# Moving the preparation of row chunks 3, 4 and 5 across the boundary between the attention stage and the feed-forward loop

## The diff under test

Five lists of step numbers change, and one branch that they make unnecessary goes. Nothing is computed otherwise.

```diff
-    STATS_AT, ROOT_AT, CENTRE_AT, SCALE_AT = (10, 12, 14, 17), (11, 13, 15, 19), (12, 14, 16, 19), (13, 15, 17)
+    STATS_AT, ROOT_AT, CENTRE_AT, SCALE_AT = (10, 12, 14, 16), (11, 13, 15, 17), (12, 14, 16, 17), (13, 15, 17, 19)
     EARLY = len(STATS_AT)
-    LATE_STATS_AT, LATE_SCALE_AT = (2, 4), (1, 3, 5)
+    LATE_STATS_AT, LATE_SCALE_AT = (1, 3), (3, 5)
@@ in vector.before(s)
             if s in LATE_SCALE_AT:
-                c = EARLY - 1 + LATE_SCALE_AT.index(s)
-                if c < EARLY:
-                    dve.wait_ge(centred[0], c + 1)
-                else:
-                    dve.wait_ge(centred[1], c - EARLY + 1)
+                c = EARLY + LATE_SCALE_AT.index(s)
+                dve.wait_ge(centred[1], c - EARLY + 1)
                 first_scale(dve, c)
```

## What the kernel has to compute

```python
h = jnp.concatenate([h, txt], axis=1)                       # (64, 96, 64)
h = h + attention(_layernorm(h, axis=-1))
h = h + ffn(_layernorm(h, axis=-1))

def step(h, _):                                             # ffn: 30 of these
    h = h + 0.01 * jnp.tanh(h)
    h = h * jax.nn.sigmoid(h)
    h = layernorm(h, ln_w, ln_b)
    h = jnp.einsum('bsc,dc->bsd', h, W) + b
    return (h, None)
```

## Where the time went without the edit

| What | Value |
|---|---|
| measured time, median of 3 | 1531.8 us (1531.44 to 1533.43) |
| the profiled execution's own time | 1533.44 us |
| span of the profile | 1531.6 us |
| mean granted TensorE clock | 0.987 of full |
| TensorE busy | 1485.3 us (97%) |
| VectorE busy | 1392.9 us (91%) |
| GpSimd busy | 1330.7 us (87%) |
| ScalarE busy | 1224.1 us (80%) |

### Profiler output for the unedited kernel

One profiled execution on the slowest core, in us unless ns is written; L12 is line 12 of the kernel. 1 busy time (PEld: TensorE's weight loads), 2 busy tenths in 40 slices (PEclk: granted clock), 3 DMA queues, 4 the chain that ended last, 5 costly groups with the idle time before them and its releaser, 6 DMA issues. The chain is left out here.

```text
span 1531.6 us, 63939 instructions
## 1 busy us (share of the span) xinstructions
PE 1485.3 (97%) x22603; PEld 1155.8 (75%) x22603; DVE 1392.9 (91%) x3311; ACT 1224.1 (80%) x2912; POOL 1330.7 (87%) x1305
## 2 busy tenths in 40 slices
PE   8899999999999999999999999999785999999998
PEld 8777777777777777777777777777774888888887
DVE  6699999999999999999999999999788999999998
ACT  3788888888888888888888888887345778788886
POOL 2499999999999999999999999999587888888887
PEclk9999999999999999999999999999896999999999
DMA  5300000000000000000000000001020000000001
GB/s 120 106 8 8 7 7 8 8 7 8 8 8 7 7 8 8 7 7 8 8 7 7 8 8 7 7 8 25 12 54 20 0 0 0 0 0 0 0 0 42
DMA packets 21721, 21.68 MB, mean 14 GB/s; under 512 B 12092, under 2 KB 19498, under 8 KB 21321
## 3 DMA queue, kind: packets, MB, share of 16 engines
q1 hardware_dynamic: 19852, 19.81, 4.8%
q0 software_dynamic: 800, 0.91, 0.2%
q10 hardware_dynamic: 1044, 0.64, 0.2%
HBM read 14.43 MB, written 6.92 MB: 14 GB/s over the span
## 5 line engine op out<-in xcount | busy, mean ns | idle before, releaser
L758 DVE SCALAR_TENSOR_TENSOR y<-ps,negb,abar 128x375 f32<-128x375 f32 x820 | 459.2, 602 | 22.0 <-PE ps L656 2.1
L634 PE MATMUL ps<-ATlo,y0hi 64*128 64x150 f16 (+1 forms) x4920 | 446.6, 215 | 0.0
L634 PE MATMUL ps<-AThi,y0hi 64*128 64x150 f16 (+1 forms) x4920 | 446.4, 218 | 0.2 <-DVE y L758 0.2
L634 PE MATMUL ps<-AThi,y0lo 64*128 64x150 f16 (+1 forms) x4920 | 446.4, 215 | 0.0
L710 POOL TENSOR_TENSOR y0lo<-y_whole,y0hi 128x384 f16<-128x384 f32 x410 | 375.2, 915 | 38.1 <-ACT y_whole L683 12.6
L724 POOL TENSOR_TENSOR y<-y 128x370 f32<-128x370 f32 x410 | 400.8, 978 | 1.0 <-DVE y L758 1.0
L1340 POOL TENSOR_TENSOR rs<-var,expo 128x8 f32<-128x8 f32 x180 | 313.5, 1752 | 51.5 <-DVE var L1407 51.5
L681 ACT ACTIVATE y0hi<-ps 128x384 f16<-128x384 f32 x410 | 217.9, 531 | 135.4 <-PE ps L616 135.4
L656 PE MATMUL ps<-z_whole,W1s 128*128 128x375 f32 x820 | 313.7, 504 | 0.0
L690 ACT ACTIVATE z_whole<-ps 128x375 f32<-128x375 f32 x615 | 293.1, 535 | 0.8 <-PE ps L634 0.7
L765 DVE TENSOR_REDUCE pooledT<-y 128x380 f32 (+1 forms) x410 | 223.0, 545 | 51.2 <-POOL y L724 50.9
(11 more groups left out here) (190 smaller groups left out, 2471.9 us busy)
## 6 DMA issues: line engine op xcount, KB each, us to landing
z_static<-z_rows SPq DMA_DIRECT2D x410, 18.0 KB
xs<-in_x_v SPq DMA_DIRECT2D x5, 720.7 KB, 8.7
z_rows<-zp SPq DMA_DIRECT2D x12, 240.0 KB
h_rows<-h SPq DMA_DIRECT2D x16, 96.0 KB, 1.8
h2r<-h_rows SPq DMA_DIRECT2D x6, 256.0 KB, 2.7
out<-h2r SPq DMA_DIRECT2D x6, 256.0 KB, 2.3
z_rows<-zp POOLq DMA_DIRECT2D x3, 240.0 KB, 2.9
h<-in_txt SPq DMA_DIRECT2D x1, 512.0 KB, 4.5
```

Of the source, the lines that this page charges most:

```text
L634: last = nc.tensor.matmul(ps[:, Z1B + 2 * p + j, f0 * V:f0 * V + w], y[rows, par, p, t * C:(t + 1) * C], a[rows, BAND0[t]:BAND0[t] + w], s ...
L758: nc.vector.scalar_tensor_tensor(y1[:, par, 2 * p + i].rearrange("p f v -> p (f v)"), ps[:, Y1B[p][i], 0:GV], negb1[:, 0:1], abar[:].rearr ...
```

## On the chip

New time over old: 0.9979, so close to no change.

| | before | after |
|---|---|---|
| measured time, median of 16 runs each | 1533.26 us (1531.43 to 1535.76) | 1529.81 us (1528.68 to 1532.48) |
| the profiled execution's own time | 1533.44 us | 1528.88 us |
| span of the profile | 1531.6 us | 1527.1 us |

The ratio is 0.9979, with a 95% interval from 0.9972 to 0.9985: about 3.2 us less, between 2.3 and 4.3 us. Where the difference sits in the traces is part of what follows.

What follows compares the result with a forecast made beforehand. VectorE's instruction order was taken to set the pace at the boundary, until TensorE's matmuls take over at about 1172 us. 3.84 - 0.7 - 0.2 = 2.9 us, less 0.3 us for the clock: about 2.6 us, 1529.2 us, range 1528.1 to 1531.2.

Steps and rivals of the forecast that it cites:

- Both waits go, worth 3.84 us: At the boundary, VectorE's waits of 3.24 us before scaling chunk 3 and 0.60 us for chunk 4's root should go.
- Chunk 3's load is in time for the earlier statistics: Chunk 3's load, issued at 1141.66 us, should land before its statistics, now ahead of attention step 17; no wait counted.
- Chunk 3's statistics, one attention step sooner, delay the end of attention by 0.7 us: Statistics ahead of step 17 on VectorE delay the chain ending attention: 0.87 us less a short wait, put at 0.7 us.
- 0.2 us of waiting for chunk 5's load: Chunk 5's load leaves 0.7 us later than 1154.87 us, its statistics wanted at about 1158 us: 0.2 us of waiting.
- 0.3 us lost to TensorE's low clock: If TensorE's clock rises less than 2.9 us sooner, the first matmul group runs slow, costing 0.3 us.
- The sum of 2.6 us, 1529.2 us, just short of 0.2%: Whole kernel: about 2.6 us gained, near 1529.2 us; a 0.2% gain would be 3.1 us.
- the larger chance: Whole kernel: chance 0.61 of a time within 0.2%, against 0.33 faster and 0.06 slower.
- The clock as the source of the whole gain: Experiments' rival: TensorE's clock, falling later and rising sooner, made the gain; filler kernels then 1 us or less apart; no chance given.

Runs made afterwards that it cites:

- smaller filler: 7 constant matmuls in each feed-forward step 0 to 4 (changed kernel: 3 in step 4), 3 in step 5; kernel before 1532.72 us, changed 1528.62 us.
- larger filler: 14 small constant matmuls for TensorE added in each of feed-forward steps 0 to 3; kernel before with it 1533.84 us, changed kernel with it 1530.01 us.

## Afterwards

### Why the prediction was right, and which of its terms were mis-sized

The main cause is VectorE's order at the boundary. Before, VectorE stood still for 3.24 us until GpSimd had rooted and centred chunk 3, and 0.60 us for the root of chunk 4; after the change neither wait exists. The piece that holds both waits, from VectorE's last multiplication of attention to its update of chunk 5 (x + 0.01 tanh(x), in loop step 5), took 18.45 us before and 14.83 us after, 3.62 us less. With small filler products that give TensorE work in between it took 18.48 us and 14.87 us, 3.61 us less, though TensorE's clock ran another course there. By the medians the change took the kernel from 1533.26 us to 1529.81 us, ratio 0.9979 (0.9972 to 0.9985), about 3.2 us; with the filler in both the medians, 1532.72 us and 1528.62 us, lay 4.1 us apart.

- *Both waits go, worth 3.84 us.* Right: neither is in the trace after the change, and the scaling of chunk 3 follows the last attention instruction at once. The rest had no slack that took the gain back, since VectorE was nearly always busy from there to the steady loop. GpSimd's root and centring of chunk 3 didn't quite fit into its idle time: its last addition but one started 1.42 us after the multiplication it adds, in place of 0.50 us. No wait of VectorE came of it.
- *Chunk 3's load is in time for the earlier statistics.* Right: they ran at 1145.02 us directly behind the instruction before them. In the profiled execution of the changed kernel the load had left at 1139.98 us, 1.68 us sooner than in the trace the prediction was read from; but where it left only 3.60 us ahead of the statistics, in the changed kernel with the smaller filler, there was no wait either.
- *Chunk 3's statistics, one attention step sooner, delay the end of attention by 0.7 us.* This term was mis-sized. The exponential of the last group did start about 0.5 us later: counted from a common attention instruction ahead of everything moved, 3.86 us with only chunk 3 moved and 3.34 us before, and 3.86 us and 3.33 us in the changed kernel and the kernel before with the smaller filler. The end of attention came only 0.34 us later in the first of these pairs (low clock at the end in both: 7.33 and 6.99 us) and 0.15 us in the second (full clock in both: 6.48 and 6.33 us). I had counted what the statistics cost in their new place and not what they had cost in the old one: there, with a scaling ahead of them, they held back VectorE's next multiplication (1147.91 us with them, 1147.56 us without, in the second pair), which frees the PSUM bank that TensorE's last product writes. TensorE stood idle for 0.99 us ahead of that product, and for 0.58 us without them.
- *0.2 us of waiting for chunk 5's load.* It was 0.42 us in the profiled run, 0.39 us with the larger filler and nothing with the smaller. VectorE wanted the data sooner, and the load left 0.09 us later although the last multiplication of attention started 0.47 us sooner: GpSimd's addition behind it, which the load needs, took 1.72 us in place of 1.16 us.
- *0.3 us lost to TensorE's low clock.* Wrong in sign in the profiled pair. The first product group ran slow (1.92 us), but it did so before as well. The clock rose about 5 us sooner, where the work had moved by 4.1 us, and one group of transposes took 0.71 us in place of 1.11 us; from VectorE's update of chunk 5 to that of loop step 7 it took 4.25 us before and 3.83 us after, 0.42 us less. With the smaller filler that piece took 3.81 us in both.
- *The sum of 2.6 us, 1529.2 us, just short of 0.2%.* The measured 1529.81 us lies in the range from 1528.1 to 1531.2 us, and luck has a part in how near it came: the base I had subtracted from, 1531.8 us, was the median of three runs and lay 1.5 us below that of sixteen, while the gain by the medians, 3.45 us, was 0.85 us larger than the sum, and the two errors partly cancel. By ratio the gain was 0.21%, just beyond the 0.2% under which I had put the larger chance, with its interval on both sides.

The 4.46 us by which the two profiled executions differ from the common instruction to the update of loop step 7 thus divide into 3.62 us for the order of VectorE, 0.42 us ahead of the end of attention and 0.42 us between the updates of chunk 5 and loop step 7. The 0.42 us ahead of the end of attention are chance: there the change costs time, and the same instructions of the kernel before took 6.99, 6.98, 6.33 and 5.95 us in four executions, with a last product of 1.51, 1.51, 0.86 and 0.91 us. The Trainium skill, "TensorE: Matmul & The Clock Gate", section "Part 1: The HAM clock gate", says that activity releases the throttle and that the point of transition shifts from run to run because the monitor isn't tied to the kernel's start. These four executions agree that the clock shifts from run to run; the reason they don't show.

The other 0.42 us may belong to the change. Of the four kernels without filler, the two with chunks 4 and 5 moved took 3.81 and 3.83 us between these updates, with the transposes of chunk 2 at 0.66 and 0.71 us; the two without took 4.25 and 4.32 us, with 1.11 and 1.12 us. The first two groups of transposes come 2.2 us apart in the former and 3.8 us in the latter. With one trace each this is not shown to be the change's work.

The clock as the source of the whole gain is refuted without the filler too: with only chunk 3 moved the profiled execution had the clock of the kernel before in the same places (last product 1.54 and 1.51 us, transposes of chunk 2 1.12 and 1.11 us) and was still 2.77 us shorter, from the common instruction to the update of loop step 11.

The two parts of the change overlap. With only chunk 3 moved the kernel took 1530.38 us (ratio 0.9980), with only chunks 4 and 5 moved 1530.99 us (0.9984): the latter put chunk 4's statistics and centring into the gap before chunk 3's scaling, which shrank from 3.24 us to 1.65 us, and removed the wait of 0.60 us. From the end of attention to the update of chunk 5 the first saves 3.18 us, the second 2.34 us, and both together 3.62 us. Whoever has one of them gets little from the other; the difference between chunk 3 alone and the full change (1530.38 and 1529.81 us) is within what these runs can tell.

What stays open: by the ratio the smaller filler didn't make the kernel before faster (1.0001, 0.9992 to 1.0010), although its profiled run was 2.2 us shorter in span. That run was the fastest of its eleven, 1.5 us below their median, and 1.8 of the 2.2 us lie ahead of the first filler product: 1.14 us ahead of the common attention instruction and 0.66 us from there to the end of attention. Behind it the traces leave 0.44 us, between the updates of chunk 5 and loop step 7, which is less than these runs can tell. Whether the filler helps the changed kernel (1528.62 us in seven runs, 1529.81 us without in sixteen) is open for the same reason.

### What to carry to other kernels

At a boundary between two pipelined stages look for an engine that waits in its own program order while work for later items lies ready behind that wait: either bring the producer of the awaited item forward, or put the ready work in front of the wait. Both fill the same gap, so expect little more than the larger of the two gains, and not the sum. When work moves to an earlier slot, subtract what it cost in the old slot from what it costs in the new one.

### What the runs showed of the hardware

- The granted clock fell while TensorE was still at work. In the kernel before it was full from 1145 to 1148 us, where TensorE was busy for 2.31 of 3 us with idle pieces of 0.58 and 0.21 us between its groups; it was 0.55 on average in the next microsecond and 0.50 from 1149 us on. In another execution the same instructions kept the full clock to the end of attention, and with the larger filler behind them it fell to 0.50 from 1150 to 1153 us although TensorE was recorded busy without a gap.
- A product of 128x128 f32 values is recorded as two matmuls; 7 products took 1.78 to 1.83 us at the high clock (0.13 us a record) and 3.36 us at the low one.
- GpSimd's power of 128x8 values took 1.64 us, and up to 2.2 us, more than its subtraction over 128x512 values (1.05 us). So a root placed late weighs more than a large elementwise pass.
- GpSimd's last addition of attention (96x256 values) took 0.73 us in the kernel before with filler, 1.16 us in the kernel before, 1.72 us in the changed one and 2.31 us with only chunk 3 moved; beside it VectorE had started one, two and three of its 128x512 scalings and updates in the last three. In the first it was VectorE's update that took longer, 1.07 to 1.12 us in place of 0.69 us. That the two engines hinder each other is inferred from these times.
